# Splitting later weights inside the embedding, and writing attention's constant rows before attention

## What was changed

The loads and splits of `others` and `sd` leave the constants. Their loads are issued by SyncE at the beginning of the embedding, ScalarE writes the high parts in step 32 of the embedding, and VectorE the rests in step 64, the first after the last sequence's rows. `moving` and `fixed` are allocated around the constants and the embedding; GpSimd zeroes their partitions 64 to 127, both buffers at once, in the constants, and VectorE writes the ones as pairs of f16 in an f32 word in steps 65 and 66 of the embedding. Attention writes neither, its loads no longer wait, and its bias is loaded with sequence 1 and not 0.

```diff
+def load_halves(sp, nat, src, landed):
+    sp.dma_start(nat[:, 0], src[0:P]).then_inc(landed, 16)
+    sp.dma_start(nat[0:REST, 1], src[P:D]).then_inc(landed, 16)
+    sp.dma_start(nat[REST:P, 1], src[P:D]).then_inc(landed, 16)
...
 def make_constants
...
-            both_halves(nat_q, 0, nq, q_in)
-            both_halves(nat_o, nq, no, o_in)
-            sp.dma_start(nat_d[:], ws_d_dram.rearrange("(f p) d -> p f d", p=P)).then_inc(d_in, 16)
+            load_halves(sp, nat_q, wall_dram[:, 0:nq], q_in)
...
+            pool.wait_ge(made, 2)
+            for stack in (moving, fixed):
+                nc.gpsimd.memset(stack[64:P].bitcast(F32), 0.0)
...
-            act.wait_ge(o_in, 48)
-            nc.scalar.activation(others[:, 0:2], nat_o[:], ACT.Copy, scale=SPLIT).then_inc(hi_done, 1)
-            act.wait_ge(d_in, 16)
-            nc.scalar.activation(sd[:, :, 0], nat_d[:], ACT.Copy, scale=SPLIT).then_inc(hi_done, 1)
...
-            dve.wait_ge(hi_done, 2)
-            nc.vector.scalar_tensor_tensor(out=others[:, 2:4], in0=nat_o[:], scalar=SPLIT, in1=others[:, 0:2],
-                                           op0=ALU.mult, op1=ALU.subtract).then_inc(lo_done, 1)
-            dve.wait_ge(hi_done, 3)
-            nc.vector.scalar_tensor_tensor(out=sd[:, :, 1], in0=nat_d[:], scalar=SPLIT, in1=sd[:, :, 0],
-                                           op0=ALU.mult, op1=ALU.subtract).then_inc(lo_done, 1)
...
 def embed_and_project
...
+        ONES = 0.007826805114746094
...
# VectorE, at the end of a step
+                if i.c == NB:
+                    dve.wait_ge(other_hi, 2)
+                    nc.vector.scalar_tensor_tensor(out=others[:, 2:4], in0=nat_o[:], scalar=SPLIT, in1=others[:, 0:2],
+                                                   op0=ALU.mult, op1=ALU.subtract)
+                    nc.vector.scalar_tensor_tensor(out=sd[:, :, 1], in0=nat_d[:], scalar=SPLIT, in1=sd[:, :, 0],
+                                                   op0=ALU.mult, op1=ALU.subtract)
+                if i.c in (NB + 1, NB + 2):
+                    nc.vector.memset((moving, fixed)[i.c - NB - 1][64:68].bitcast(F32), ONES)
...
# ScalarE, at the end of a step
+                if i.c == NB // 2:
+                    act.wait_ge(o_in, 48)
+                    nc.scalar.activation(others[:, 0:2], nat_o[:], ACT.Copy, scale=SPLIT).then_inc(other_hi, 1)
+                    act.wait_ge(d_in, 16)
+                    nc.scalar.activation(sd[:, :, 0], nat_d[:], ACT.Copy, scale=SPLIT).then_inc(other_hi, 1)
...
# SyncE, ahead of the first step
+            load_halves(sp, nat_o, wall_dram[:, nq:nq + no], o_in)
+            sp.dma_start(nat_d[:], ws_d_dram.rearrange("(f p) d -> p f d", p=P)).then_inc(d_in, 16)
...
 def attention
...
-        def fixed_rows(engine, waits, a):
-            for stack in (moving, fixed):
-                engine.memset(stack[64:P, a].bitcast(F32), 0.0).then_inc(set_up[a], 1)
-            waits.wait_ge(set_up[a], 2)
-            for stack in (moving, fixed):
-                engine.memset(stack[64:68, a], 1.0).then_inc(set_up[a], 1)
...
-            fixed_rows(nc.gpsimd, pool, 1)
...
-                if t.c == 0:
+                if t.c == 1:
                     sp.dma_start(bias[:], b_out.to_broadcast([P, D])).then_inc(bias_in, 16)
-                if t.c < 2:
-                    sp.wait_ge(set_up[t.c], 4)
...
-            fixed_rows(nc.vector, dve, 0)
```

More of the change, by code:

```diff
@@ L121, in block, with make_constants @@
         return self.ctx.enter_context(self.nc.Block())
-def make_constants(nc, k, ws_dram, x_dram, dims, qkv, others, sd, wall_dram, ws_d_dram):
+def load_halves(sp, nat, src, landed):
+    sp.dma_start(nat[:, 0], src[0:P]).then_inc(landed, 16)
+    sp.dma_start(nat[0:REST, 1], src[P:D]).then_inc(landed, 16)
+    sp.dma_start(nat[REST:P, 1], src[P:D]).then_inc(landed, 16)
+def make_constants(nc, k, ws_dram, x_dram, dims, qkv, moving, fixed, wall_dram):
     NT = dims["NT"]
-    nq, no, nd = qkv.shape[2], others.shape[2], sd.shape[1]
+    nq = qkv.shape[2]
     with Mem(nc, "const") as m:
@@ L133, in make_constants @@
         nat_q = m.sb("nat_q", [P, 2, nq], F32)
-        nat_o = m.sb("nat_o", [P, 2, no], F32)
-        nat_d = m.sb("nat_d", [P, nd, D], F32)
         cols = m.bank("cols")[:, 0:NT]
@@ L138, in make_constants @@
         floats, turned, done = m.sem("floats"), m.sem("turned"), m.sem("done")
-        q_in, o_in, d_in, hi_done, lo_done = (m.sem(x) for x in ("q_in", "o_in", "d_in", "hi_done", "lo_done"))
+        q_in, hi_done, lo_done = (m.sem(x) for x in ("q_in", "hi_done", "lo_done"))
         block = m.block()
@@ L196, in _, with embed_and_project @@
             pe.transpose(cols, rowsf[:], k["eye32"][0:NT, 0:NT]).then_inc(turned, 1)
-def embed_and_project(nc, k, dims, emb, wqkv, stack_dram, v_dram, h_dram):
+def embed_and_project(nc, k, dims, emb, wqkv, moving, fixed, others, sd, wall_dram, ws_d_dram, stack_dram, v_dram, h_dram):
     NB = dims["NB"]
@@ L207, in embed_and_project @@
         HALF = D // 2
+        ONES = 0.007826805114746094
+        nq, no, nd = wqkv.shape[2], others.shape[2], sd.shape[1]
+        nat_o = m.sb("nat_o", [P, 2, no], F32)
+        nat_d = m.sb("nat_d", [P, nd, D], F32)
+        o_in, d_in, other_hi = m.sem("o_in"), m.sem("d_in"), m.sem("other_hi")
         ROWS_AHEAD = 3
@@ L493, in _, with attention @@
                 sp.wait_ge(squares_out[a], 16 * uses)
-def attention(nc, k, dims, w_out, b_out, stack_dram, v_dram, h_dram, h1_dram, pack_dram):
+def attention(nc, k, dims, moving, fixed, w_out, b_out, stack_dram, v_dram, h_dram, h1_dram, pack_dram):
     NB, group = dims["NB"], dims["group"]
@@ L515, in attention @@
     with Mem(nc, "att") as m:
-        moving = m.sb("moving", [P, 2, HEADS, SEQ], F16)
-        fixed = m.sb("fixed", [P, 2, HEADS, SEQ], F16)
         dist = [m.sb(f"dist{i}", [P, HEADS, W], F32) for i in range(R)]
@@ L544, in attention @@
             m.sem(x) for x in ("stat", "aggr", "var", "rstd", "xn", "xhi", "xlo"))
-        padded, halved, set_up = m.sem("padded"), m.sem("halved"), m.sems("set_up", 2)
+        padded, halved = m.sem("padded"), m.sem("halved")
         bias_in = m.sem("bias_in")
@@ L1831, in language_model_block @@
                      sd=kept.sb("sd", [P, FS // P, 2, D], F16))
[L1832 to L1836, removed]
+            with Mem(nc, "stacks") as stacks:
+                moving = stacks.sb("moving", [P, 2, HEADS, SEQ], F16)
+                fixed = stacks.sb("fixed", [P, 2, HEADS, SEQ], F16)
+                with Mem(nc, "first") as m:
+                    wqkv_stack = m.sb("wqkv", [P, 4, 2 * D], F16)
+                    make_constants(nc, k, ws, x, dims, wqkv_stack, moving, fixed, wall)
+                    embed_and_project(nc, k, dims, emb, wqkv_stack, moving, fixed, others, w["sd"], wall, ws_d,
+                                      stack_dram, v_dram, h_dram)
+                attention(nc, k, dims, moving, fixed, out_stack, b_out, stack_dram, v_dram, h_dram, h1_dram, pack_dram)
             counts = kept.sb("counts", [P, E, P], F16)
```

## The program it belongs to

```python
w = round(clip(weight / weight_scale, -127, 127))
h = take(w, x, axis=0) * weight_scale                  # embedding
qkv = layernorm(h) @ W_qkv.T                           # Q = K, and V, 12 heads of 16
dist = sqrt(max(sq_i + sq_j - 2 q_i.q_j, 0))           # per head
attn = softmax(-dist * 16 ** -0.5)
h = h + (attn @ v) @ W_out.T + b_out
x = layernorm(h)
scores = sigmoid(x @ gate_weight.T)                    # 16 experts, each takes its 2048 best tokens
h = h + scatter_add(topk_score * expert(x[topk_ids]))  # silu(x Wg) * (x Wu) @ Wd
h = h + silu(x @ Ws_g.T) * (x @ Ws_u.T) @ Ws_d.T       # shared expert
```

## Where the time went without the edit

| what | before |
|---|---|
| median of 3 runs | 2634.41 us |
| the profiled execution's own time | 2639.26 us |
| its span | 2637.6 us |
| TensorE matmul busy | 2400.3 us (91%) |
| VectorE busy | 1975.9 us (75%) |
| ScalarE busy | 1452.1 us (55%) |
| GpSimd busy | 1398.5 us (53%) |
| mean granted TensorE clock | 0.971 of full speed |

### Its profile

One profiled execution on the slowest core, in us unless ns is written; L12 is line 12 of the kernel. 1 busy time (PEld: TensorE's weight loads), 2 busy tenths in 40 slices (PEclk: granted clock), 3 DMA queues, 4 the chain that ended last, 5 costly groups with the idle time before them and its releaser, 6 DMA issues. The chain is left out here.

```text
span 2637.6 us, 69257 instructions
## 1 busy us (share of the span) xinstructions
PE 2400.3 (91%) x27356; PEld 1964.5 (74%) x27356; DVE 1975.9 (75%) x4293; ACT 1452.1 (55%) x1844; POOL 1398.5 (53%) x1607
## 2 busy tenths in 40 slices
PE   4999589999999866999975999999999999999997
PEld 3777356666666656888854888888888888888886
DVE  7999699999999954788855676766666666666664
ACT  4777499999999943333332444444444444444442
POOL 6887137777777780111123555555555555555553
PEclk9999699999999998999987999999999999999999
DMA  5776567666766527233333555554555555544542
GB/s 143 215 216 206 124 141 170 158 170 158 170 158 170 138 92 240 70 88 94 83 96 85 102 103 103 102 103 89 85 100 106 100 104 101 104 91 80 101 73 33
DMA packets 358884, 320.77 MB, mean 122 GB/s; under 512 B 159008, under 2 KB 331424, under 8 KB 358560
## 3 DMA queue, kind: packets, MB, share of 16 engines
q1 hardware_dynamic: 303264, 247.09, 36.7%
q0 software_dynamic: 55296, 69.25, 16.3%
HBM read 185.61 MB, written 105.38 MB: 110 GB/s over the span
## 5 line engine op out<-in xcount | busy, mean ns | idle before, releaser
L958 PE MATMUL experts_gu_ps<-experts_chunks,weights_wgu 128*128 128x256 f16 x6144 | 703.5, 273 | 10.3 <-DMA experts_chunks<-experts_rows 9.0
L958 PEld LDWEIGHTS experts_gu_ps<-experts_chunks,weights_wgu 128*128 128x128 f16 x6144 | 598.8, 98 | 76.6 <-DMA experts_chunks<-experts_rows 9.1
L997 ACT ACTIVATE experts_silu<-experts_gu_ps 128x512 f32<-128x512 f32 x384 | 208.4, 595 | 663.6 <-PE experts_gu_ps L963 663.6
L1631 POOL DMA_INDIRECT out<-experts_y,experts_ids x256 | 408.1, 1594 | 262.0 <-DVE experts_y L1732 203.5
L1011 DVE SCALAR_TENSOR_TENSOR experts_h<-experts_gu_ps,experts_silu 128x512 f32<-128x512 f32 x384 | 247.7, 686 | 373.9 <-PE experts_gu_ps L963 295.0
L1619 POOL DMA_INDIRECT experts_rows<-packs,experts_ids x256 | 251.2, 981 | 321.6 <-DVE experts_ids L1714 255.0
L979 PE MATMUL experts_y_ps<-weights_wd,experts_h_hi 128*128 128x192 f16 x3072 | 396.3, 246 | 0.6 <-DVE experts_h_lo L1018 0.6
L800 DVE TENSOR_SCALAR att_dist<-att_d_ps 128x512 f32<-128x512 f32 x576 | 378.0, 682 | 22.1 <-PE att_d_ps L695 11.6
L979 PE MATMUL experts_y_ps<-weights_wd,experts_h_lo 128*128 128x192 f16 x1536 | 377.7, 246 | 0.0
L1018 DVE TENSOR_TENSOR experts_h_lo<-experts_h,experts_h_hi 128x512 f16<-128x512 f32 x384 | 265.9, 692 | 42.8 <-DVE experts_h_lo L1018 1.0
L979 PEld LDWEIGHTS experts_y_ps<-weights_wd,experts_h_hi 128*128 128x128 f16 x3072 | 269.4, 98 | 18.0 <-issue 14.6
(11 more groups left out here) (219 smaller groups left out, 4534.3 us busy)
## 6 DMA issues: line engine op xcount, KB each, us to landing
att_moving<-stack SPq DMA_DIRECT2D x128, 192.0 KB
att_fixed<-stack SPq DMA_DIRECT2D x256, 96.0 KB
packs<-att_xpack SPq DMA_DIRECT2D x64, 224.0 KB, 3.0
gates_pack<-packs SPq DMA_DIRECT2D x32, 448.0 KB, 4.8
values<-emb_vals SPq DMA_DIRECT2D x64, 204.0 KB, 3.0
att_vals<-values SPq DMA_DIRECT2D x64, 204.0 KB
h<-emb_h SPq DMA_DIRECT2D x64, 192.0 KB
stack<-emb_q_parts SPq DMA_DIRECT2D x64, 192.0 KB
```

The source lines that it names most:

```text
L958: pe.matmul(self.gu_ps[v][:, half, j, :], w[v][j][:, s, cols], chunks[v][:, x, tokens], start=j == 0 and c == 0, stop=False, skip_group_ch ...
L997: self.nc.scalar.activation(self.silu[:, u % 2], self.gu_ps[u % 2][:, :, 0, :], ACT.Silu, scale=1.0 / SPLIT).then_inc(self.silu_done, 1)
L1631: nc.gpsimd.indirect_dma_start(out=out_dram, in_=y[:, a, s, :], in_offset=None, compute_op=ALU.add, out_offset=bass.IndirectOffsetOnAxis(a ...
```

## Measured

Change in run time: -0.27%.

The changed kernel took 2629.70 us, median of 10 runs (2627.14 to 2632.82), against 2635.87 us for the kernel before, median of 10 (2629.39 to 2644.78). The ratio is 0.9973, with a 95% interval from 0.9961 to 0.9986: some 7 us of 2636 (3.7 to 10.3) faster. The forecast was 12.1 us. The profiled execution took 2632.82 us with a span of 2631.1 us, 6.5 us less than the 2637.6 us of before; its mean granted TensorE clock is 0.968. Both profiled executions are on the long side of their kernel: 2632.82 us is the longest of the ten after, and 2639.26 us lies 3.4 us above the median before.

The account below looks back on a forecast made before the run. Most engines stand still in the constants and at attention's start, held by weight rests and constant rows: 8.1 + 9.9 - 1.5 - 1.7 - 2.7 = 12.1 us; 2634.4 - 12.1 = 2622.3 us, 8 in 10 between 2617 and 2629.

Parts of the forecast that it names:

- within 0.3%: Whole kernel: case that its time stays within 0.3% of the kernel before; chance 0.13.
- faster: Whole kernel: case that the change makes it faster, beyond the 0.3% border; chance 0.84.
- The constants give back 8.1 us: Constants: the QKV split ends the stage at 7.75 us, not VectorE's sd rests at 15.82; 8.1 us won.
- Attention's start gives back 9.9 us: Attention's start: SyncE issues the first stack load at once, not held from 282.27 to 292.15 us; 9.9 us won.
- The weight loads hold the first gather by 1.5 us: Embedding's beginning: weight loads share the DMA engines with the first row gathers; 1.5 us lost.
- ScalarE's splits cost 1.7 us in the middle: Middle of the embedding: two splits, 1.83 and some 0.7 us, in a step with 0.85 us idle; about 1.7 us lost.
- The embedding's tail, behind the last sequence's rows, costs 2.7 us: Embedding's last steps: VectorE gets 8.2 us of rests and memsets, partly delaying the freeing of PSUM banks; 2.7 us lost.
- All later stages keep their length: Stages after attention's start: they follow one another behind barriers and should keep their length; no time won or lost.

## Review

### Why the prediction was right in its direction and too high by some 5 us

The main cause of the gain is attention's start. Before, SyncE held the first stack load for 10 us while memsets wrote zeros and ones; with them written ahead, the stage's first instruction to TensorE's first distances takes 8.35 us instead of 17.18. With this half of the change alone the kernel ran at a ratio of 0.9979 (0.9966 to 0.9991), 2630.13 against 2637.51 us. In the profile of that run attention's start gave 9.2 us and the tail took 2.7 of them back; another 5.2 us came from the embedding's loop, where nothing had changed, and how many of its ten executions had them is not known. The other half, the loads and splits of later weights taken out of the constants, ends the constants 8.3 us earlier and pays more than half of it back: alone it moved the first distances by 3.7 us and the time by a ratio of 0.9996 (0.9986 to 1.0005), no difference that can be measured.

The ratio of the whole change, 0.9973, makes 2627.3 us of the 2634.41 that the forecast started from, inside its range of 2617 to 2629 (the median itself, 2629.70, lies 0.7 above it, beside a median before of 2635.87). But it is a gain of 0.27%: the forecast gave "within 0.3%" a chance of 0.13 and "faster" 0.84, and the interval (0.14 to 0.39%) lies on both sides of that border.

Point by point, in the profiled pair of executions:

- *The constants give back 8.1 us, as the QKV split ends them and GpSimd's memsets do not.* Right: 8.3 us; the memsets ended at 7.34 us, the split at 7.52.
- *Attention's start gives back 9.9 us.* Right in mechanism, 8.8 us in size. The hold of 10 us went, but the first matmul came 8.35 us behind the first load, where it had been 7.11 before. SyncE took 4.16 us to issue the loads of the first sequence, where it had taken 3.16; why is open.
- *The weight loads hold the first gather by 1.5 us.* Measured 2.2. Issued in step 8 of the embedding instead, they let the first row operation come 2.1 us earlier but made two steps 3.1 us longer; 0.58 us were left at the last row operation.
- *ScalarE's splits cost 1.7 us in the middle.* 1.35 us in that step.
- *The embedding's tail, behind the last sequence's rows, costs 2.7 us for the rests and two memsets on VectorE.* 3.7 us. Moving the two memsets to the idle GpSimd gave back 2.2 of them. Part of the other 1.5 was not in the forecast at all: beside VectorE's rest of the weights GpSimd's last subtraction took 3.01 us and not 0.43, and held the last sequence's transposes; with the rests one step later it took 0.42 us again and the tail was 0.65 us shorter. The Trainium skill says, in "SBUF — State Buffer", section "SBUF: two separate sides", that VectorE and GpSimd share a pair of ports as an exclusive lock, and that the one which comes second is blocked for the whole instruction of the other, also when VectorE reads two inputs from SBUF while GpSimd reads there; by that rule the trace agrees: the rest reads two tiles, began 0.11 us before the subtraction and lasted 2.17 us, and the subtraction stood until behind it. It ended at 266.04 us, where the rest ended at 265.09 and a second one, begun at 265.02, at 265.76: it stood through both, which is more than one instruction's length.
- *All later stages keep their length.* This is the step that failed. Up to the first distances the terms above sum to 9.96 us; forecast were 12.1. Another 3.5 us went inside attention, with no instruction changed there: 0.7 up to the first transposes, 1.2 from there to the first output copied, 1.5 behind. The middle 1.2 go with the clock, by comparison and not by a test that changed this clock alone. In the changed kernel's profile the first transposes and values met TensorE at a mean granted clock of 0.72 (groups of 1.06 us instead of 0.60, and TensorE busy for all of 8.40 us), before at 1.00 (busy for 6.40 of 7.20 us); over eight profiled executions of eight kernels this stretch took 7.2 to 7.4 us where the clock was 0.84 or more, 7.8 and 7.9 at 0.78 and 0.79, and 8.4 at 0.72. While attention filled, ahead of that stretch, the clock had been at its lower level, 1.2 GHz, for most of the time in both kernels (mean 0.65 before and 0.58 after, where 0.50 is that level), and TensorE waited for VectorE again and again. The first 0.7 us do not go with it: that stretch took 40.5 us at a clock of 0.54 and 40.3 at 1.00. Products that nobody reads, added to keep TensorE busy through the fill, raised its mean clock from 0.58 to 1.00, but it fell to 0.79 right behind and the whole kernel did not gain (2631.98 us, ratio 0.9983, 0.9973 to 0.9993). Of the last 1.5 us a sequence near the end shows 0.5 (9.2 us at a clock of 0.81, before 8.7 at 1.00); the rest is open.

How much of these 3.5 us belongs to the change is open. Five variants, either half of the change alone and three that moved a piece or two of it, have the same instructions from the first distances on. They took 698.5 to 700.4 us up to the gate stage, the kernel before 698.1 us and the changed kernel 701.6 us, each in one execution. So the loss was 0.4 to 3.5 us, and the pair that was compared shows the most of it, by luck of the execution. Even the stages behind attention, alike in all, took from 1637.0 to 1643.3 us.

The forecast of 2622.3 us was an account of one execution to a tenth of a microsecond, while the kernel before alone runs from 2629.39 to 2644.78 us. The comparison that holds is the ratio, and it says 3.7 to 10.3 us: under the 12.1 forecast. The account up to the first distances, 9.96, lies inside it, at its upper end.

### What to carry to other kernels

Setup that stands in front of a stage's first load is worth most of its length when it is written while another stage runs (here 8.8 of the 10 us that it held the load); but put it on the engine that is idle there, and do not give it to the engine whose next instruction frees a bank. When work is moved out of an idle stretch into a pipeline, sum what each step pays: of 8.3 us won by emptying the constants, 2.2 went to the first gathers, which ran beside the weight loads, 1.4 to one step of the loop and 1.5 to the tail. Differences of a few us at the end of a kernel of 2.6 ms need marks in the trace: compare stage by stage, since stages without a changed instruction moved by as much between executions (1637.0 to 1643.3 us behind attention, 233.5 to 238.6 us in the embedding's loop).

### What the runs showed of the hardware that was not expected

- The embedding's loop has two step lengths for the same instructions, 3.61 and 3.82 us. One execution stayed at 3.61 for 21 steps and then went to 3.82 for good; that is 4.4 of the 5.2 us by which its loop was shorter. In the longer step a VectorE instruction of 0.43 us takes 0.82, beside a GpSimd subtraction; that it sets the step is not shown. None of the other kernels' profiles kept the short step beyond step 9.
- A memset of f32 words took as long per element as one of f16: 4 partitions of 3072 elements took 2.62 us on VectorE in both, so the ones of both buffers, as words, took what one buffer had taken. The Trainium skill, "VectorE: DVE Perf Modes", section "Zero memsets can be issued as uint32 (trn2)", says that a memset costs one cycle per element whatever the type; on the type the trace agrees, also for a value that is not zero.
- In the constants a conversion on VectorE (128x128, int32 to f32) took 0.81 us beside GpSimd's memset of the stacks (0.23 us before, and with only that half of the change left out), without moving the end of the stage.
